# Attention A's front: half of the second weights to ScalarE, three low parts to GpSimd, first scores behind the selection

**Profile.** The page is one execution under the profiler, slowest core; times in us unless marked ns, Lnnn a source line. Parts: engine busy times, 40 slices in busy tenths (PEclk is TensorE's granted clock), DMA queues, the critical chain, the costliest instruction groups (busy, mean ns, idle before and its releaser), DMA issues. The chain is left out here.

```text
span 276.5 us, 5009 instructions; the slowest of 8 cores (271.6 to 276.5 us)
## 1 busy us (share of the span) xinstructions
PE 255.6 (92%) x1701; PEld 218.4 (79%) x1701; DVE 187.6 (68%) x444; ACT 161.7 (58%) x328; POOL 158.6 (57%) x218
## 2 busy tenths in 40 slices
PE   7599899999999998999988999989989999998795
PEld 5488678667678787788878899888989879986584
DVE  7778978678658667566648668477674786935543
ACT  8507538788725435459658366684666847673242
POOL 8341544001402446895899799797997878472400
PEclk9899959999999999999999799999999999999999
DMA  5927690000040494002144370342703401000001
GB/s 139 272 111 131 103 223 5 4 1 2 0 135 0 131 340 177 0 2 65 70 134 133 105 232 7 135 135 62 264 19 135 133 0 40 0 2 1 0 2 39
DMA packets 10281, 24.13 MB, mean 87 GB/s; under 512 B 1488, under 2 KB 4432, under 8 KB 10256
## 3 DMA queue, kind: packets, MB, share of 16 engines
q1 hardware_dynamic: 7376, 15.42, 19.5%
q0 software_dynamic: 2880, 8.39, 9.8%
HBM read 21.19 MB, written 0.26 MB: 78 GB/s over the span
## 5 line engine op out<-in xcount | busy, mean ns | idle before, releaser
L1115 DVE TENSOR_TENSOR attn<-relu 128x512 f32<-128x512 f32 x32 | 29.4, 922 | 18.3 <-ACT relu L774 18.2
L774 ACT ACTIVATE relu<-psum,bias,scale 128x256 f32<-128x256 f32 x64 | 31.8, 569 | 7.1 <-PE psum L1686 6.8
L465 POOL TENSOR_TENSOR w_lo<-w_raw,w_hi 128x512 fp32r<-128x512 f32 (+1 forms) x24 | 27.2, 1156 | 8.6 <-DMA w_hi<-in_wb 8.6
L975 DVE CUSTOM_DVE_ANT_0 xn<-psum,maskrow 128x512 f32<-128x512 f32 (+1 forms) x64 | 27.5, 487 | 6.6 <-PE psum L1353 6.2
L1699 PE MATMUL psum<-attn,vsb 128*128 128x256 f32 x128 | 31.6, 391 | 0.0
L683 ACT ACTIVATE U<-psum 128x512 f32<-128x512 f32 (+1 forms) x48 | 22.0, 528 | 10.6 <-PE psum L1377 10.4
L1699 PEld LDWEIGHTS psum<-attn,vsb 128*128 128x128 f32 x128 | 24.2, 198 | 2.9
L549 POOL TENSOR_TENSOR g_lo<-gated,g_hi 128x256 fp32r<-128x256 f32 x16 | 13.8, 862 | 11.2 <-ACT g_hi L822 11.1
L1372 PE MATMUL psum<-qs,ks 128*128 128x512 f32 (+1 forms) x64 | 18.1, 381 | 0.3 <-ACT U L683 0.3
L1353 PE MATMUL psum<-ks,qs 128*128 128x512 f32 (+1 forms) x64 | 16.4, 372 | 1.1 <-POOL ks L416 0.3
L1685 PE MATMUL psum<-q_hi,kst 128*128 128x256 f32 x64 | 17.0, 293 | 0.0
(11 more groups left out here) (235 smaller groups left out, 803.8 us busy)
## 6 DMA issues: line engine op xcount, KB each, us to landing
w_raw<-in_wb SPq DMA_DIRECT2D x8, 896.0 KB, 4.6
w_hi<-in_wb POOLq DMA_DIRECT2D x8, 640.0 KB, 4.8
ffn_raw<-in_w SPq DMA_DIRECT2D x3, 768.0 KB, 8.9
wo_hi<-in_wb POOLq DMA_DIRECT2D x8, 256.0 KB, 4.8
kpair<-U SPq DMA_DIRECT2D x9, 128.0 KB, 3.6
qs<-U SPq DMA_DIRECT2D x9, 128.0 KB, 3.8
qw_raw<-in_wq SPq DMA_DIRECT2D x4, 256.0 KB, 4.3
qw_hi<-in_wq POOLq DMA_DIRECT2D x4, 256.0 KB, 3.7
```

What stands on the lines that cost most here:

```text
L465: pool.tensor_tensor(w_lo[p % 2][:, at], w_raw[p % 2][:, at], w_hi[p % 2][:, at].bitcast(F32), ALU.subtract).then_inc(w_lo_set, 1)
L774: act.activation(relu[hh][:, j, :], bank[SIM_BANKS[j // 2]][:, (j % 2) * OWN:(j % 2 + 1) * OWN], ACT.Relu, bias=bias[p % 2][:, j, hh:hh + ...
L975: last = dve.tensor_tensor_reduce(masked[:, (3 * n + j) % 2, c:c + w], bank[to][:, c:c + w], maskrow[:, S - w:S], 1.0, -3.0e38, ALU.add, A ...
L1115: dve.tensor_tensor(attn[hh][:, 2 * i:2 * i + 2, :], r, r, ALU.mult).then_inc(attn_set, 1)
```

**Old kernel.**

| what | value |
|---|---|
| median of 3 runs | 280.71 us |
| profiled execution: its own time, its span | 278.27 us, 276.5 us (slowest core, core 4) |
| spans of the 8 cores | 271.6 (core 7) to 276.5 us (core 4) |
| busy share of the span, core 4 | TensorE 92%, VectorE 68%, ScalarE 58%, GpSimd 57% |
| granted TensorE clock, 12 to 16 us, cores 0 to 7 | 1.00, 0.57, 1.00, 0.58, 0.62, 0.59, 1.00, 1.00 |
| granted TensorE clock, 34 to 38 us, cores 0 to 7 | 0.50, 1.00, 1.00, 0.73, 0.69, 1.00, 1.00, 1.00 |
| granted TensorE clock, 38 to 44 us, cores 0 to 7 | 0.87, 1.00, 1.00, 0.90, 0.64, 1.00, 1.00, 1.00 |

**Reference program.**

```python
def _L0_attn_a_ref(x, Wq_sem, Wk_sem, Wq_geo, Wk_geo, Wv, Wo):
    ...
    q_sem = _split_heads(x @ Wq_sem.T, H)
    k_sem = _split_heads(x @ Wk_sem.T, H)
    q_geo = _rope(_split_heads(x @ Wq_geo.T, H))
    k_geo = _rope(_split_heads(x @ Wk_geo.T, H))
    v = _split_heads(x @ Wv.T, H)
    q = jnp.concatenate([q_sem, q_geo], axis=-1)
    k = jnp.concatenate([k_sem, k_geo], axis=-1)
    ...
    scores = jnp.einsum('bhqd,bhkd->bhqk', q, k).astype(jnp.float32) * scale
    scores = jnp.where(causal, scores, jnp.finfo(jnp.float32).min)
    attn = jax.nn.softmax(scores, axis=-1).astype(v.dtype)
    out = jnp.einsum('bhqk,bhkd->bhqd', attn, v)
    ...
x = x + _L0_attn_a_ref(_layernorm(x, axis=-1), ...)
x = x + _L0_ffn_ref(_layernorm(x, axis=-1), ...)
x = x + _L0_attn_b_ref(_layernorm(x, axis=-1), ...)
x = x + _L0_ffn_ref(_layernorm(x, axis=-1), ...)
```

**Patch.**

- The four copies that round the second half (k = 1) of the q and k weights were all on VectorE; ScalarE now makes two of them, behind the high part of the layernormed tokens.
- The low parts of groups 1, 2 and 3 move from VectorE to GpSimd, ahead of the stacked keys of group 1. VectorE keeps group 0's, now behind both rotations of group 1, under a semaphore of its own.
- GpSimd's low part of the value weights no longer waits for two low parts of the groups.
- TensorE runs the first scores ahead of the projection of group 3, and the second scores ahead of the first values; VectorE takes the first row maxima ahead of group 3's rotations.

```diff
@@ block.sync
-                sp.wait_ge(pj_lo, g + 1)
+                sp.wait_ge(pj_lo, g)
@@ block.gpsimd
-            pool.wait_ge(pj_lo, 2)
             pool.wait_ge(wa_hi, 1)
...
+            def parts_low(g):
+                pool.wait_ge(pj_hi, g + 1)
+                pool.tensor_tensor(parts_of(g, 1).bitcast(F32R), rot[:, g % 2, 1], parts_of(g, 0), ALU.subtract).then_inc(pj_lo, 1)
...
+            for g in range(1, NG):
+                parts_low(g)
             stack_keys(1)
@@ block.scalar
             ln_high(0)
+            act.wait_ge(wqk_in[1], 16)
+            for first, raw_at, n in WQK[1::2]:
+                act.activation(of_groups(big_hi, 1, first, n), wqk_of(1, raw_at, n), ACT.Copy).then_inc(wq_hi[1], 1)
...
-                            act.wait_ge(pj_lo, NG)
+                            act.wait_ge(first_lo, 1)
+                            act.wait_ge(pj_lo, NG - 1)
@@ block.vector
-            for i, (first, raw_at, n) in enumerate(WQK):
+            for first, raw_at, n in WQK[0::2]:
                 dve.tensor_copy(of_groups(big_hi, 1, first, n), wqk_of(1, raw_at, n)).then_inc(wq_hi[1], 1)
...
+                if g == 2:
+                    dve.wait_ge(first_lo, 1)
+                if g == 3:
+                    dve.wait_ge(pj_lo, 1)
...
-            rotate_plain(0)
-            rotate_swapped(0)
-            for g in (1, 2, 3):
+            for g in range(NG):
+                if g == NG - 1:
+                    dve.wait_ge(mask_in, 16)
+                    row_max(0)
                 rotate_plain(g)
-                rotate_low(g - 1)
                 rotate_swapped(g)
-            dve.wait_ge(mask_in, 16)
+                if g == 1:
+                    rotate_low()
             for n in range(STEPS):
-                row_max(n)
-                if n == 0:
-                    rotate_low(3)
+                if n:
+                    row_max(n)
@@ block.tensor
             select()
+            scores1(0)
             project_parts(3)
-            scores1(0)
+            scores1(1)
             project_tokens(0)
-            scores1(1)
             project_tokens(1)
             scores1(2)
```

More of the change, by code:

```diff
@@ L193, in program @@
             "ln_stats", "ln_mv", "ln_eps", "ln_rstd", "ln_xn", "ln_tp", "ln_hi", "ln_lo"))
-        (pj_mm, pj_t, pj_rot, pj_hi, pj_lo, v_mm, v_out, vg_pad) = (sem(n) for n in (
-            "pj_mm", "pj_t", "pj_rot", "pj_hi", "pj_lo", "v_mm", "v_out", "vg_pad"))
+        (pj_mm, pj_t, pj_rot, pj_hi, first_lo, pj_lo, v_mm, v_out, vg_pad) = (sem(n) for n in (
+            "pj_mm", "pj_t", "pj_rot", "pj_hi", "first_lo", "pj_lo", "v_mm", "v_out", "vg_pad"))
         (p1_mm, p1_red, m_split, m_tr, m_copied) = (sem(n) for n in (
@@ L921, in _, with rotate_low @@
             dve.wait_ge(trig_in, 2 * 16)
[L924 to L930, removed]
+            def rotate_low():
+                dve.wait_ge(pj_hi, 1)
+                dve.tensor_tensor(parts_0[:, 1], rot[:, 0, 1], parts_0[:, 0].bitcast(F32), ALU.subtract).then_inc(first_lo, 1)
             def rotate_plain(g):
@@ L1335, in select @@
                         if n == 0:
-                            pe.wait_ge((pj_hi, pj_lo)[part], 1)
+                            pe.wait_ge((pj_hi, first_lo)[part], 1)
                         last = pe.matmul(bank[to], sel[:, part, s, c, :], parts_0[:, part], start=(part == 0), stop=(part == 1))
```

**Estimate beforehand.** VectorE's copies, then its chain to about 37 us, then TensorE from 39.95 us were taken as bounds. 1.3 us where TensorE takes over plus 0.2 us of the front made 1.5 us, giving 279.2 us, range 277.3 to 281.0.

**Outcome.** Faster: a run takes 1.0% less time than it did.

The changed kernel takes 277.88 us (median of 15 executions, 276.85 to 279.66); the kernel before took 280.88 us beside it (median of 15, 279.72 to 284.05). The ratio is 0.9898, with a 95% interval of 0.9871 to 0.9926: 2.9 us less, of 2.1 to 3.6 us. The forecast was 279.2 us, a gain of 1.5 us. The profiled execution of the changed kernel took 278.00 us, the one of before 278.27 us. That is an uncommonly quick execution of the kernel before, so the two spans don't show the gain. Ratios, and means over several executions, leave out the executions in which the cores of one die ran long at a lower clock, while medians count them all.

What follows compares the result with a forecast made beforehand.

Steps and rivals of the forecast that it cites:

- The front: Up to the first projection: VectorE's copies end near 10.7 instead of 11.7 us, so TensorE starts some 0.2 to 0.3 us earlier.
- The middle: From the projections to about 37 us: three subtractions leave VectorE, 2.1 us in all, of which 1.3 us count.
- behind it TensorE is bound, so the gain stays: From 39.95 us VectorE waits for TensorE, which sets the pace; the 1.5 us gained ahead was to remain.
- The clock as a risk on both sides: At 34 to 44 us a dip spared or brought to more cores: 1 to 2 us on the slowest core.
- less idling could spare a dip: Less TensorE idling could avoid a lower clock at 34 to 44 us, worth 1 to 2 us on the slowest core.
- The idle time of TensorE behind the selection: TensorE waits some 0.4 us for ScalarE's first key of the selection, near 23.6 us, and projects group 3 later.
- GpSimd's low parts delayed no scores: GpSimd's three subtractions end near 30.5 us, where it started the stacked keys before, so no scores come later.

**Why the prediction was right in its direction and range, and too small in its gain.**

**The main cause.** With two of the four weight copies on ScalarE no core runs the first projection at the lower clock any more, and the low parts and the new order shorten VectorE's chain and come with a higher clock behind it. On the average core 2.6 us are gained, and half of that or more is TensorE's granted clock: an estimate of 1.2 to 1.6 us, with 1.0 to 1.4 us of shorter waits and less work beside it. It comes from the spans and clocks of all cores in the executions compared: 22 of the kernel before average 276.2 us a core at a clock of 0.9815, 15 of the changed kernel 273.6 us at 0.9898. From core to core the span falls by about 200 us per 1.0 of clock within the kernel before and by 141 within the changed one, so the 0.0083 more of clock are 1.2 to 1.6 us. These executions were not all taken on one chip; the 2.9 us of the slowest core were measured side by side.

The kernels that have only a part of the change split the gain in a like way. Each row is compared with executions of the kernel before taken beside it, except the last; the clock's share is the estimate at 200 us per 1.0.

| kernel | executions | mean clock | mean span of a core | gain on it | of that by clock |
|---|---|---|---|---|---|
| before, beside the next four | 22 | 0.9815 | 276.2 | | |
| the copies alone | 10 | 0.9847 | 275.0 | 1.2 | 0.6 |
| the change with the copies back on VectorE | 8 | 0.9877 | 274.3 | 1.9 | 1.2 |
| before, with four more idle matmuls | 12 | 0.9833 | 275.7 | 0.5 | 0.4 |
| the change, with two idle matmuls fewer | 5 | 0.9890 | 273.1 | 3.0 | 1.5 |
| before, beside the next two | 15 | 0.9822 | 275.6 | | |
| the change with the order of before | 5 | 0.9876 | 273.1 | 2.5 | 1.1 |
| the change with the low parts back on VectorE | 10 | 0.9860 | 273.7 | 1.9 | 0.8 |
| the change | 15 | 0.9898 | 273.6 | 2.6 | 1.6 |

So the copies alone bring 0.6 us by clock and 0.5 otherwise, the low parts and the order alone 1.2 and 0.6. Together that is a little more than what the whole change brings.

**Where the clock came back.** One place is shown, the first projection. Four of eight cores had 0.57 to 0.62 of the clock there before, after idling 1.6 to 2.9 us ahead of it, and no core does in the changed kernel. The projection took 3.96 to 4.14 us on those four and 2.98 to 3.09 us on the rest. With the copies back on VectorE four cores are low there again, with the copies alone one. Idle time alone moves it too: four more idle matmuls in the kernel before left no core low, and two fewer in the changed kernel made two low.

The other place, 30 to 46 us, is not as plain. Before, three cores fell there, which cost 2.2 us each from the first rotation to the output projection (63.35 against 61.14 us). With the copies back on VectorE no core fell there and none with two idle matmuls fewer, but in the changed kernel's own trace six cores did. Windows of its core 1 (busy us of TensorE, its weight loads, VectorE, ScalarE and GpSimd, then granted clock, DMA share, GB/s):

```profile
core 1: us, PE busy (x) PEld busy (x) DVE busy (x) ACT busy (x) POOL busy (x), PEclk, DMA share, GB/s
32.00:36.00 4.00, 4.00 (x18) 3.38 (x19) 3.49 (x13) 2.05 (x4) 2.44 (x4) 0.57 0.82 163
36.00:44.00 8.00, 7.92 (x54) 5.92 (x56) 7.60 (x33) 6.65 (x15) 4.27 (x5) 1.00 0.68 119
```

What shrank in that trace is the price of a fall. Five cores fell at 32.2 to 32.7 us, were back by 36.1 us, and took 60.85 us over the stretch, 0.2 more than the two at full clock; the sixth was back at 39.4 us and took 61.95. With the order of before two cores fell at the same place, 32.5 to 36.0 us, and took 61.62 and 61.78 us, 1.2 more than the 60.54 of its three cores at full clock. In the changed kernel such a fall coincides with the held operations of VectorE described below, so that the two are not paid one after the other; this is argued, not shown. The metric is the slowest core, and the latest core reached the output projection at 75.5 us instead of 79.1.

The two traces can't show the clock's whole gain: both have a mean clock of 0.985 over their cores, above the kernel before's average and below the changed kernel's. The Trainium skill (TensorE: Matmul & The Clock Gate, "What's actually happening") says that the array's clock is gated by how busy it has been, between half and full rate; by that rule, the trace agrees: the granted clock is recorded as 0.50 or 1.00 in all eight traces, with values between only where a window holds both.

**The front, forecast at 0.2 to 0.3 us by an earlier start.** The step that failed is the size of this term and its reason. The start did not move on average (10.86 before, 10.94 us after). But the projection became 0.77 us shorter: 0.5 us by the clock (3.55 on average, 3.06 for the four cores of before at full clock), and 0.3 us more behind that, since VectorE, with two copies less, also makes the tokens' and weights' low parts earlier (at full clock it took 3.07 to 3.08 us with the copies back, and 2.62 to 2.96 us with the copies alone). With the copies alone the kernel took 279.92 us beside 281.4 us, 1.4 us less by the ratio with an interval of 0.2 to 2.5 us. The reasoning looked at when VectorE releases TensorE, and not at the rate at which TensorE then runs.

**The middle, forecast at 1.3 us.** This is the shorter chain of rotations, low parts and row maxima on VectorE. It went as forecast up to where it was followed: on core 4 the second maxima start 1.25 us earlier after the first rotation, and step 0's transposed scores come 1.6 us earlier on the average core (19.00 after 20.62 us). The step "behind it TensorE is bound, so the gain stays" failed. On cores at full clock 1.1 us is given back from there to the output projection (41.70 after 40.59 us), and the net is 0.5 us (60.64 after 61.14). Two small VectorE operations on the maxima of a pair of heads lie between these maxima and TensorE's transposes. In the second pair they met GpSimd's keys, in the fourth its subtraction of the output weights, and took 1.44 and 1.51 us on core 5 instead of 0.39 and 0.34. That this hold is what was given back is borne out by two cores where it was shorter: of 18 cores at full clock, in the changed kernel and in it with the copies back or with two idle matmuls fewer, 16 had 1.43 to 1.45 us in the second pair and needed 41.65 to 41.81 us to the output projection; the other two had 0.72 and 0.73 us and needed 40.53.

What the middle brought beyond its 0.5 us is clock: with the copies back on VectorE, so without the gain of the front, the kernel still took 278.91 us beside 281.4, 2.2 us less by the ratio (1.4 to 3.0), and its mean clock was 0.9877 after 0.9815.

On this hold, the Trainium skill (SBUF — State Buffer, "SBUF: two separate sides") says that a VectorE operation with two SBUF inputs and a GpSimd operation that reads SBUF take a shared port pair by turns, each for its whole instruction. By that rule, the trace agrees: the held ones read SBUF twice, and the row maxima, with one input in PSUM, are not held.

**The clock as a risk on both sides.** This was the right worry, with the wrong place in the forecast: "less idling could spare a dip" was put into the range and not into the sum, though two of the three cores that fell were the slowest of that execution (276.5 and 276.4 us). The idle time of TensorE behind the selection, forecast at 0.4 us, was 0.49 us of wait of its weight loads on core 4, and lowered no clock there. GpSimd's low parts delayed no scores, as forecast; its keys begin at 28.80 after 30.22 us on core 4, where the first rotation came 2.05 us earlier.

**What stays open.** Why TensorE's clock falls on some cores at 30 to 46 us and not on others was not isolated. Part of the middle alone does not settle it: a core at the lower clock there was seen on 3 of 8 cores before, on 6 with the copies alone, 5 with the order back and 4 with the low parts back, but also on 6 of the changed kernel, and all these counts are of one execution each. In time, the change with the order of before (0.9896) and with the low parts back on VectorE (0.9919) cannot be told from the whole change (0.9898), so nothing says which of the two should be kept. Since the copies alone give 0.5% and the rest alone 0.8%, beside 1.0% for both, the shares may add within their intervals or overlap a little.

**What to carry to other kernels.**

Price a change of TensorE's idle time by the granted clock of every core ahead of and behind it: where the metric is the slowest core, a half clock on three or four cores can weigh as much as the microseconds on the path. Take the mean clock from many executions, since one trace can be far from it, and read a window's clock together with its neighbours: 0.80 in 34 to 38 us was the end of a fall to 0.50 that had begun at 32.2 us. When work moves from VectorE to GpSimd, look for the small VectorE operations with both inputs in SBUF that will then run beside it, and not only for the moved work. A gain followed up to the point where another engine takes over should be followed once more behind it, with every meeting of the two engines shifted in time.

**What the runs showed of the hardware.**

- The cores of one execution differ in where their clock falls: in one profile of the kernel before, 0.50, 0.73 and 0.69 at 34 to 38 us on cores 0, 3 and 4, and 1.00 on the other five, with the same program.
- What a fall of the clock costs depends on where it lies: half clock from about 32.5 to 36 us cost 0.2 us in the changed kernel and 1.2 us with the order of before.
- A gap of one length doesn't decide the clock: with 1.64 us of idle time ahead of the first projection two cores of the changed kernel stayed at full clock, while in the kernel before cores with 1.59 and 1.65 us fell to 0.59 and 0.57.
- A VectorE operation on 8 elements a partition took up to 1.22 us beside a GpSimd operation, seven times its 0.17 us.
